# The selective scan rebuilt: state groups outside, half of the products turned on TensorE, the rest shared between VectorE and GpSimd

## Chip, cores and metric

The program runs on one core of one Trainium2 chip. The metric is the device time of one execution in microseconds (us). A core has TensorE (matrix products), VectorE, ScalarE and GpSimd, each working through its own list of instructions, and queues that issue transfers (here SyncE's and ScalarE's).

## The reference, cut to what matters

Two layers: a Mamba mixer over 4096 positions, an adapter with selected experts, attention, and a second expert layer. The change touches only the recurrence of the mixer: 512 channels with 16 states each.

```python
deltaA = jnp.exp(jnp.einsum('bld,dn->bldn', delta, A))
dBu = jnp.einsum('bld,bln,bld->bldn', delta, Bm, u)
def step(state, inp):
    dA_t, dBu_t, C_t = inp
    state = dA_t * state + dBu_t
    y_t = jnp.einsum('bdn,bn->bd', state, C_t)
    return (state, y_t)
...
y = ys.transpose(1, 0, 2) + u * D_param
y = y * jax.nn.silu(z)
```

So for each channel d, state n and position l three things are made besides the recurrence itself: the decay exp(delta·A), the input product delta·u·B, and after it the product of state and C, summed over the 16 states.

## The kernel before

`build` runs ten stages one after the other, each between barriers; `mixer_scan` (line 312) is the second. A tile of the scan has 128 channels on the partitions and 512 positions (`TC`) on the free axis. The 4096 positions are 8 chunks; the 512 channels are 4 blocks d; the 16 states are 4 groups g of `GN` = 4. A chunk is therefore 16 *tiles* q, each one block and one group: four states, 128x2048 numbers. Before, the block is the outer index and the group the inner one (`d, g = divmod(q, NG)`).

Each tile takes these steps, every engine in the order of its own loop, with semaphores between them:

- GpSimd makes `du` = delta·u once per block (line 402), ScalarE copies it into PSUM (`p_du`, line 451).
- The input product du·B for four states goes into `h`: on VectorE (line 510) for the groups 0, 1 and 2, on GpSimd (line 411) for group 3. B and C, which are equal for all channels, come from DRAM spread over the 128 partitions (`rep`, eight loads of 1 MB in a chunk, issued on ScalarE's queue).
- ScalarE makes the decay of one state, exp(delta·A), into one of four PSUM banks (`p_dA`, line 464).
- VectorE scans one state after the other along the 512 positions (line 517), in place in `h`; ScalarE copies the last column away as the next chunk's start (line 456).
- GpSimd multiplies the four scanned states by C into `hC` (line 421), for every tile.
- TensorE adds the four of them into `p_y` by products with the identity (line 555), after u·D (line 552). VectorE multiplies the finished block by the gate into `yz` (line 528), which goes back to DRAM.

`h` and `hC` are rings of four tiles: a tile's product may be written when the tile four before it has been multiplied by C. The chunks are loops of the program (`Fori`), apart from the first and the last.

## Time and profile before

| | us |
|---|---|
| three runs, median (lowest to highest) | 3661.36 (3658.6 to 3666.03) |
| the profiled execution, whole time | 3667.78 |
| its span, first to last instruction | 3665.8 |
| mean granted TensorE clock in the span | 0.909 of full speed |
| scan: first product on VectorE / last gate product, starts | 254.13 / 1190.12 |

Durations in the text are those of the profiled execution. Its whole time lies 2.0 us above its span and 6.4 us above the median. A granted clock of 1.00 is 2.4 GHz and of 0.50 is 1.2 GHz. VectorE starts an instruction while the one before it drains, so the step from one start to the next is less than the length that a row gives.

### The profile page before, as it was taken

What the parts mean: (1) busy time and instruction counts of PE and PEld (TensorE: products, weight loads), DVE (VectorE), ACT (ScalarE), POOL (GpSimd) and SP (SyncE); (2) the same over time, 40 slices, a digit from 0 to 9 for tenths busy, and PEclk for the clock granted to TensorE, in tenths of its full rate; (3) what the DMA queues carried; (4) which work ended last, traced back from release to release, by engine and by line L of the source; (5) the groups of instructions that cost most, each with busy time, mean ns of one, the idle gap of its engine ahead of it and who ended that gap; (6) DMA issues with size and microseconds to landing.
All of it is one profiled execution on the core that took longest, in us unless ns stands there. A gap on an engine that the chain in (4) does not pass through costs nothing. (4 is left out here: it accounts for less than half of the span.)

```text
span 3665.8 us, 45726 instructions
## 1 busy us (share of the span) xinstructions
PE 2977.5 (81%) x13432; PEld 1246.5 (34%) x13433; DVE 2743.4 (75%) x4989; ACT 1863.1 (51%) x3761; POOL 1081.6 (30%) x876
## 2 busy tenths in 40 slices
PE   8846666766657779999999999999999998729993
PEld 3312222222222645322333332333332322616662
DVE  6758899999998446898889988898886754523335
ACT  6753444444433114556776777777777766202221
POOL 0007878988788104310002100101000012240003
PEclk9867888888888889999999999999999999759997
DMA  3253555344650415400011000100000000641113
GB/s 152 106 143 91 123 126 112 95 96 120 126 122 24 154 37 154 109 12 7 7 34 32 13 7 22 38 13 13 11 11 2 2 4 14 235 155 32 32 33 102
DMA packets 184602, 249.44 MB, mean 68 GB/s; under 512 B 35074, under 2 KB 112132, under 8 KB 184052
## 3 DMA queue, kind: packets, MB, share of 16 engines
q1 hardware_dynamic: 148356, 166.77, 15.6%
q10 hardware_dynamic: 29568, 58.72, 7.7%
q0 software_dynamic: 6512, 21.89, 1.7%
q8 instruction: 85, 1.39, 0.2%
q14 instruction: 81, 0.66, 0.1%
HBM read 173.27 MB, written 73.66 MB: 67 GB/s over the span
## 5 line engine op out<-in xcount | busy, mean ns | idle before, releaser
L1411 ACT ACTIVATE xt<-s_p 128x512 f32<-128x512 f32 (+3 forms) x2304 | 1115.1, 582 | 482.5 <-PE s_p L1307 480.8
L1433 DVE TENSOR_REDUCE s_mx<-s_p 128x1 f32<-128x512 f32 x1792 | 1096.8, 681 | 168.4 <-PE s_p L1296 168.1
L1296 PE MATMUL s_p<-s_ks,s_qs 96*128 96x512 bf16 (+3 forms) x2304 | 821.2, 365 | 37.6 <-DVE s_mx L1433 29.0
L555 PE MATMUL s_p_y<-s_hC,ident 128*128 128x512 f32 x1024 | 559.9, 699 | 354.7 <-POOL s_hC L421 354.3
L1307 PE MATMUL s_p<-s_qs,s_ks 99*128 99x512 bf16 (+3 forms) x2304 | 821.0, 365 | 20.0 <-ACT xt L1411 10.6
L517 DVE TENSOR_TENSOR_SCAN s_h<-s_p_dA,s_state,s_h 128x512 f32<-128x512 f32 x512 | 615.0, 1264 | 40.4 <-POOL s_h L411 29.6
L421 POOL TENSOR_TENSOR s_hC<-s_h,s_rep 128x2048 f32<-128x2048 f32 x128 | 577.1, 4517 | 100.5 <-DVE s_h L517 55.1
L1262 POOL TENSOR_SCALAR_AFFINE_SELECT xt<-xt 128x128 f32<-128x128 f32 x512 | 150.8, 294 | 1445.2 <-ACT xt L1411 1420.4
L464 ACT ACTIVATE s_p_dA<-s_delta,s_A 128x512 f32<-128x512 f32 x512 | 346.4, 688 | 367.5 <-DVE s_h L517 365.8
L1326 PE MATMUL s_p_oT<-xt,s_v 128*17 128x512 f32 (+3 forms) x4608 | 516.0, 564 | 0.0
L555 PEld LDWEIGHTS s_p_y<-s_hC,ident 128*128 128x128 f32 x1024 | 218.4, 224 | 695.9 <-POOL s_hC L421 455.7
L1296 PEld LDWEIGHTS s_p<-s_ks,s_qs 96*128 96x128 bf16 x2304 | 223.1, 97 | 527.3 <-DVE s_mx L1433 301.7
L1307 PEld LDWEIGHTS s_p<-s_qs,s_ks 99*128 99x128 bf16 x2304 | 222.2, 97 | 342.4 <-ACT xt L1411 232.7
L1428 DVE CUSTOM_DVE_ANT_0 s_p<-s_p,s_mask 128x128 f32<-128x128 f32 (+3 forms) x512 | 235.6, 523 | 84.4 <-PE s_p L1296 83.7
L510 DVE TENSOR_TENSOR s_h<-s_p_du,s_rep 128x2048 f32<-128x2048 f32 x96 | 217.7, 2268 | 55.1 <-ACT s_p_du L451 34.6
L1326 PEld LDWEIGHTS s_p_oT<-xt,s_v 128*17 128x17 f32 x4608 | 106.9, 97 | 253.3 <-issue 146.4
L2002 ACT COPY expert_in<-s_p_h 128x512 f32<-128x512 f32 x39 | 22.9, 586 | 298.4 <-PE s_p_h L1951 298.4
L411 POOL TENSOR_TENSOR s_h<-s_du,s_rep 128x2048 f32<-128x2048 f32 x32 | 144.6, 4519 | 68.2 <-DMA s_rep<-bc 68.2
L1951 PE MATMUL s_p_h<-w,expert_in 128*128 x312 | 148.8, 600 | 0.5 <-issue 0.5
L1969 PE MATMUL s_p_y<-w,expert_in 128*128 x624 | 144.2, 383 | 1.1 <-ACT expert_in L2010 1.1
...
L176 PE MATMUL s_p_proj<-s_xT,s_w_in 128*128 (+1 forms) x256 | 123.8, 646 | 9.5 <-DMA s_w_dt<-in_w_dt 9.5
...
## 6 DMA issues: line engine op xcount, KB each, us to landing
s_rep<-bc ACTq DMA_DIRECT2D x56, 1024.0 KB, 21.1
...
```

What stands on the lines that cost most here:

```text
L421: pool.tensor_tensor(hC[q % RA][:], h[q % RH][:], rep[:, 1, g * GN:(g + 1) * GN, :], ALU.mult).then_inc(hc_ready, 1)
L464: nc.scalar.activation(p_dA[(q * GN + n) % RD][:], delta[:, d, :], ACT.Exp, scale=A[:, d, g * GN + n:g * GN + n + 1]).then_inc(da_ready, 1)
L510: nc.vector.tensor_tensor(hb[:], p_du[d % RU][:].to_broadcast([P, GN, TC]), rep[:, 0, g * GN:(g + 1) * GN, :], ALU.mult).then_inc(dbu_read ...
L517: nc.vector.tensor_tensor_scan(hb[:, n, :], p_dA[k % RD][:], hb[:, n, :], state[:, d, at:at + 1], ALU.mult, ALU.add).then_inc(scanned, 1)
L555: mm = nc.tensor.matmul(p_y[d % 2][:], ident[:], hC[q % RA][:, n, :], start=False, stop=g == NG - 1 and n == GN - 1)
L1262: pool.affine_select(out=pt[j % RPQ][:, hh, x * P:(x + 1) * P], in_=pt[j % RPQ][:, hh, x * P:(x + 1) * P], compare_op=ALU.is_ge, fill=0.0, ...
L1296: mm = nc.tensor.matmul(p[:, 0:w], qs[0:SR, q_slot(ph), hh * TC + i * P:hh * TC + (i + 1) * P], ks[0:SR, k_slot(G, kc), hh * TC:hh * TC + ...
L1307: nc.tensor.matmul(p_2[k % R2B][:, off:TC], ks[0:SR + 3, k_slot(G, g), hh * TC + x * P:hh * TC + (x + 1) * P], qs[0:SR + 3, q_slot(ph), hh ...
L1326: mm = nc.tensor.matmul(p_oT[hh * 32:hh * 32 + VC, off:TC], v[:, 4 * g + x, G * GH + hh, :], pt[j % RPQ][:, hh, off:TC], start=g == 0 and ...
L1411: nc.scalar.activation(pt[j % RPQ][:, hh, off:TC], p_2[k % R2B][:, off:TC], ACT.Exp, scale=DH ** -0.5).then_inc(exp_ready, 1)
L1428: nc.vector.tensor_tensor_reduce(out=p_1[n % R1B][:, 0:w], in0=p_1[n % R1B][:, 0:w], in1=mask1[:, TC - w:TC], scale=1.0, scalar=NEG, op0=A ...
L1433: nc.vector.reduce_max(mx[:, ph % 2, hh * 4 + i, kc:kc + 1], p_1[n % R1B][:, 0:w], AXX).then_inc(s1_taken, 1)
```

## The change

`mixer_scan` is written anew; all other stages keep their text. The 16 tiles of a chunk now run with the group outside and the block inside (`g, d = divmod(q, ND)`), and all 128 tiles T are written out without a loop. The input product has three makers: VectorE for q 0 to 3, GpSimd for q 8 to 11, and TensorE with ScalarE for the groups 1 and 3 (q 4 to 7 and 12 to 15). For these, `du` is turned once a chunk so that positions lie on the partitions (`turn_du`, `take_du`); there B is one number per partition, so ScalarE multiplies by it as a scale (`make`, sixteen instructions of 128x512 for a group, all four blocks at once), and TensorE turns each state back into PSUM (`turn_back`, four transposes for each state of each tile), where the scan reads it. The decay of such a tile lies in SBUF (`dA`) instead. B is spread over the partitions only for two groups, C as before, so a chunk has six loads of 1 MB instead of eight, on SyncE's queue.

```diff
-    RH, RA, RD, RU = 4, 4, 4, 2
-    POOL_G = (3,)
...
+    NT = NC * Q
+    RH, RA, RD, RC, RB = 4, 3, 3, 2, 2
+    LAG = 3
+    B_G = [0, 2]
+    PE_G = [1, 3]
+    POOL_Q = (8, 9, 10, 11)
...
+    MAKE = {0: (0, 0), 1: (0, 1), 2: (0, 2), 3: (0, 3), 8: (1, 0), 9: (1, 1), 10: (1, 2), 11: (1, 3)}
...
+    def of(T):
+        c, q = divmod(T, Q)
+        g, d = divmod(q, ND)
+        return c, q, g, d
+
+    def kind(T):
+        q = T % Q
+        return "PE" if q // ND in PE_G else "POOL" if q in POOL_Q else "DVE"
...
+        duT = m.sb("s2_duT", [P, JT, ND * P])
+        dubT = m.sb("s2_dubT", [P, GN, JT, ND * P])
+        dA = [m.sb(f"s2_dA{i}", [P, TC]) for i in range(RD)]
...
+        p_op = [m.ps(f"s2_p_op{i}", [P, TC]) for i in range(RD)]
+        p_m = m.ps("s2_p_m", [P, 1, TC])
+        p_y = [m.ps(f"s2_p_y{i}", [P, TC]) for i in range(ND)]
...
+                for T in range(NT):
+                    c, q, g, d = of(T)
+                    if g == 0 and c + 1 < NC:
+                        sp.wait_ge(d_done, c * ND + d + 1)
+                        load_inputs(c + 1, d)
...
+                    if T >= 1 and (T - 1) % ND == ND - 1:
+                        i = (T - 1) // ND + RC
+                        if i < NC * NG:
+                            sp.wait_ge(hc_ready, T)
+                            load_c(i)
...
+                    pool.wait_ge(du_in[d], 32 * (c + 1))
+                    if c:
+                        pool.wait_ge(turned, c * NTAKE)
+                        pool.wait_ge(du_copied, sum(T < c * Q for T in DVE_AT))
+                    pool.tensor_tensor(du[:, d, :], delta[c % 2][:, d, :], u[:, d, :], ALU.mult).then_inc(du_ready, 1)
...
+                def product(T):
+                    c, q, g, d = of(T)
+                    i = c * len(B_G) + B_G.index(g)
+                    if T >= RH:
+                        pool.wait_ge(state_ready, T - RH + 1)
+                        pool.wait_ge(hc_ready, T - RH + 1)
+                    pool.wait_ge(du_ready, c * ND + d + 1)
+                    pool.wait_ge(b_in[i % RB], 16 * (i // RB + 1))
+                    pool.tensor_tensor(h[T % RH][:], du[:, d:d + 1, :].to_broadcast([P, GN, TC]),
+                                       rep_b[i % RB][:], ALU.mult).then_inc(pool_dbu, 1)
...
+                for T in range(NT):
+                    c, q, g, d = of(T)
+                    i = T // ND
...
+                        pool.wait_ge(c_in[i % RC], 16 * (i // RC + 1))
+                    pool.wait_ge(scanned, (T + 1) * GN)
+                    if T >= RA:
+                        pool.wait_ge(sum_done, T - RA + 1)
+                    pool.tensor_tensor(hC[T % RA][:], h[T % RH][:], rep_c[i % RC][:], ALU.mult).then_inc(hc_ready, 1)
+                    if 9 <= q < 9 + ND and c + 1 < NC:
+                        delta_u(c + 1, q - 9)
+                    if T + 3 in POOL_AT:
+                        product(T + 3)
...
+                def take_du(c, t):
+                    act.wait_ge(turned, c * NTAKE + t + 2)
+                    nc.scalar.copy(duT[:, t, :], p_m[:, 0, :]).then_inc(turned_taken, 1)
+
+                def copy_du(T):
+
+                    c, q, g, d = of(T)
+                    n = DVE_AT.index(T)
+                    act.wait_ge(du_ready, c * ND + d + 1)
+                    act.wait_ge(turned_taken, (c + 1) * NTAKE)
+                    if n:
+                        act.wait_ge(dbu_ready, n)
+                    nc.scalar.copy(p_m[:, 0, :], du[:, d, :]).then_inc(du_copied, 1)
+
+                def make(c, i, n):
+
+                    last = (c * len(PE_G) + i) * ND * GN
+                    if last:
+                        act.wait_ge(back_mm, last - GN + n + 1)
+                    act.wait_ge(turned_taken, (c + 1) * NTAKE)
+                    at = PE_G[i] * GN + n
+                    for t in range(JT):
+                        mul = nc.scalar.activation(dubT[:, n, t, :], duT[:, t, :], ACT.Copy, scale=bT[:, t, at:at + 1])
+                    mul.then_inc(made, 1)
...
+                for T in range(NT):
+                    c, q, g, d = of(T)
+                    if q == 0 or g == 0:
+                        act.wait_ge(du_in[d], 32 * (c + 1))
+                    for n in range(GN):
+                        k = T * GN + n
+                        wait_scans(act, k - RD + 1)
+                        to = dA if kind(T) == "PE" else p_op
+                        nc.scalar.activation(to[k % RD][:], delta[c % 2][:, d, :], ACT.Exp,
+                                             scale=A[:, d, g * GN + n:g * GN + n + 1]).then_inc(da_ready, 1)
+                    if q in MAKE:
+                        make(c, *MAKE[q])
+                    if T:
+                        keep_state(T - 1)
+                    if c + 1 < NC:
+                        if q == 13:
+                            take_rows(c + 1)
+                        elif q in (14, 15):
+                            take_du(c + 1, 2 * (q - 14))
+                            take_du(c + 1, 2 * (q - 14) + 1)
+                    if T + 1 in DVE_AT:
+                        copy_du(T + 1)
...
+                for T in range(NT):
+                    c, q, g, d = of(T)
+                    hb = h[T % RH]
+                    if kind(T) == "POOL":
+                        dve.wait_ge(pool_dbu, POOL_AT.index(T) + 1)
+                    elif T >= RH:
+                        dve.wait_ge(state_ready, T - RH + 1)
+                        dve.wait_ge(hc_ready, T - RH + 1)
+                    if kind(T) == "DVE":
+                        n, i = DVE_AT.index(T), c * len(B_G) + B_G.index(g)
+                        dve.wait_ge(du_copied, n + 1)
+                        dve.wait_ge(b_in[i % RB], 16 * (i // RB + 1))
+                        nc.vector.tensor_tensor(hb[:], p_m[:].to_broadcast([P, GN, TC]), rep_b[i % RB][:],
+                                                ALU.mult).then_inc(dbu_ready, 1)
+                        dve.wait_ge(dbu_ready, n + 1)
+                    for n in range(GN):
+                        k = T * GN + n
+                        at = g * GN + n
+                        dve.wait_ge(da_ready, k + 1)
+                        if kind(T) == "PE":
+                            dve.wait_ge(back_mm, PE_AT.index(T) * GN + n + 1)
+                            first, second = dA[k % RD], p_op[k % RD][:]
+                        else:
+                            first, second = p_op[k % RD], hb[:, n, :]
+                        nc.vector.tensor_tensor_scan(hb[:, n, :], first[:], second, state[:, d, at:at + 1],
+                                                     ALU.mult, ALU.add).then_inc(scanned, 1)
+                    if T >= Q and q < ND:
+                        epilogue(c - 1, q)
...
+                def turn_du(c, t):
+                    pe.wait_ge(turned_taken, c * NTAKE + t + 1)
+                    pe.wait_ge(du_ready, (c + 1) * ND)
+                    for d in range(ND):
+                        tr = pe.transpose(p_m[:, 0, d * P:(d + 1) * P], du[:, d, t * P:(t + 1) * P], ident[:])
+                    tr.then_inc(turned, 1)
+
+                def turn_back(T, n):
+
+                    c, q, g, d = of(T)
+                    k = T * GN + n
+                    pe.wait_ge(made, (c * len(PE_G) + PE_G.index(g)) * GN + n + 1)
+                    wait_scans(pe, k - RD + 1)
+                    for t in range(JT):
+                        tr = pe.transpose(p_op[k % RD][:, t * P:(t + 1) * P], dubT[:, n, t, d * P:(d + 1) * P], ident[:])
+                    tr.then_inc(back_mm, 1)
...
+                def add_state(T, n):
+
+                    c, q, g, d = of(T)
+                    if g == 0 and n == 0:
+                        if c:
+                            pe.wait_ge(yz_ready, (c - 1) * ND + d + 1)
+                        pe.wait_ge(du_in[d], 32 * (c + 1))
+                        pe.wait_ge(du_ready, c * ND + d + 1)
+                        nc.tensor.matmul(p_y[d][:], diag[:, d, :], u[:, d, :], start=True, stop=False).then_inc(d_done, 1)
+                    pe.wait_ge(hc_ready, T + 1)
+                    mm = nc.tensor.matmul(p_y[d][:], ident[:], hC[T % RA][:, n, :],
+                                          start=False, stop=g == NG - 1 and n == GN - 1)
+                    if n == GN - 1:
+                        mm.then_inc(sum_done, 1)
...
+                for T in range(NT + LAG):
+                    c, q, g, d = of(T)
                     for n in range(GN):
...
+                        if T < NT and kind(T) == "PE":
+                            turn_back(T, n)
+                        if T >= LAG:
+                            add_state(T - LAG, n)
+                        if T < NT and c + 1 < NC:
+                            if q == 13 and n == 0:
+                                turn_rows(c + 1)
+                            elif q in (14, 15) and n in (0, 2):
+                                turn_du(c + 1, 2 * (q - 14) + n // 2)
```

Three places show how the order of instructions moves. In these rows ISA and REGISTER_ALU are waits and the arithmetic of the loop, SCALAR_TENSOR_TENSOR is the scan, and the line numbers of the second listing of each place are those of the changed kernel. The first place is GpSimd's, from the second group of a chunk on. `hC` is the product with C, `h` the input product, `du` is delta·u; digits are buffer numbers. Before, in the loop over chunks:

```order
L421 TENSOR_TENSOR s2_hC0<-s2_h0,s2_rep 128x2048
L406 REGISTER_ALU
L408 ISA
L411 TENSOR_TENSOR s2_h3<-s2_du,s2_rep 128x2048
L419 REGISTER_ALU
L420 REGISTER_ALU
L421 TENSOR_TENSOR s2_hC1<-s2_h1,s2_rep 128x2048
L400 ISA
L401 REGISTER_ALU
L402 TENSOR_TENSOR s2_du<-s2_delta,s2_u 128x512
```

and now, in chunk 0 from q 4 to q 10:

```order
L487 TENSOR_TENSOR s2_hC1<-s2_h0,s2_rep_c1 128x2048
L487 TENSOR_TENSOR s2_hC2<-s2_h1,s2_rep_c1 128x2048
L474 TENSOR_TENSOR s2_h0<-s2_du,s2_rep_b1 128x2048
L487 TENSOR_TENSOR s2_hC0<-s2_h2,s2_rep_c1 128x2048
L474 TENSOR_TENSOR s2_h1<-s2_du,s2_rep_b1 128x2048
L487 TENSOR_TENSOR s2_hC1<-s2_h3,s2_rep_c1 128x2048
L474 TENSOR_TENSOR s2_h2<-s2_du,s2_rep_b1 128x2048
L487 TENSOR_TENSOR s2_hC2<-s2_h0,s2_rep_c0 128x2048
L474 TENSOR_TENSOR s2_h3<-s2_du,s2_rep_b1 128x2048
L487 TENSOR_TENSOR s2_hC0<-s2_h1,s2_rep_c0 128x2048
L464 TENSOR_TENSOR s2_du<-s2_delta1,s2_u 128x512
L487 TENSOR_TENSOR s2_hC1<-s2_h2,s2_rep_c0 128x2048
```

The four input products stood one per block, each three tiles ahead of its use; they now stand together between the C products of q 5 to 8, and the four `du` of the next chunk follow those of q 9 to 12.

The second place is TensorE's, at q 14. `p_y` sums the states, `p_op` takes states turned back, `p_m` takes `du` turned. Before, a chunk was only this:

```order
L552 MATMUL s2_p_y0<-s2_u,s2_diag 128x512
L553 ISA
L555 MATMUL s2_p_y0<-s2_hC0,ident 128x512 x4
L553 REGISTER_ALU
L555 MATMUL s2_p_y0<-s2_hC1,ident 128x512 x4
L553 REGISTER_ALU
L555 MATMUL s2_p_y0<-s2_hC2,ident 128x512 x4
```

and now, from the first state of q 14 (the sums are those of three tiles earlier):

```order
L636 MATMUL s2_p_op0<-ident,s2_dubT 128x128 x4
L649 MATMUL s2_p_y3<-s2_hC0,ident 128x512
L626 MATMUL s2_p_m<-ident,s2_du 128x128 x4
L636 MATMUL s2_p_op1<-ident,s2_dubT 128x128 x4
L649 MATMUL s2_p_y3<-s2_hC0,ident 128x512
L636 MATMUL s2_p_op2<-ident,s2_dubT 128x128 x4
L649 MATMUL s2_p_y3<-s2_hC0,ident 128x512
L626 MATMUL s2_p_m<-ident,s2_du 128x128 x4
L636 MATMUL s2_p_op0<-ident,s2_dubT 128x128 x4
L649 MATMUL s2_p_y3<-s2_hC0,ident 128x512
L636 MATMUL s2_p_op1<-ident,s2_dubT 128x128 x4
```

A sum of one state now follows each turning back, and the turns of the next chunk's `du` stand between them in the same list.

The third place is VectorE's, where a tile with a product of VectorE's own (line 510) is followed by one without. Before, at the groups 2 and 3 of a block:

```order
L510 TENSOR_TENSOR s2_h2<-s2_p_du0,s2_rep 128x2048
L517 SCALAR_TENSOR_TENSOR s2_h2<-s2_p_dA0,s2_state,s2_h2 128x512
L517 SCALAR_TENSOR_TENSOR s2_h2<-s2_p_dA1,s2_state,s2_h2 128x512
L517 SCALAR_TENSOR_TENSOR s2_h2<-s2_p_dA2,s2_state,s2_h2 128x512
L517 SCALAR_TENSOR_TENSOR s2_h2<-s2_p_dA3,s2_state,s2_h2 128x512
L517 SCALAR_TENSOR_TENSOR s2_h3<-s2_p_dA0,s2_state,s2_h3 128x512
```

and now, at q 3 and the first scans of q 4:

```order
L591 TENSOR_TENSOR s2_h3<-s2_p_m,s2_rep_b0 128x2048
L603 SCALAR_TENSOR_TENSOR s2_h3<-s2_p_op0,s2_state,s2_h3 128x512
L603 SCALAR_TENSOR_TENSOR s2_h3<-s2_p_op1,s2_state,s2_h3 128x512
L603 SCALAR_TENSOR_TENSOR s2_h3<-s2_p_op2,s2_state,s2_h3 128x512
L603 SCALAR_TENSOR_TENSOR s2_h3<-s2_p_op0,s2_state,s2_h3 128x512
L603 SCALAR_TENSOR_TENSOR s2_h0<-s2_dA1,s2_state,s2_p_op1 128x512
L603 SCALAR_TENSOR_TENSOR s2_h0<-s2_dA2,s2_state,s2_p_op2 128x512
L603 SCALAR_TENSOR_TENSOR s2_h0<-s2_dA0,s2_state,s2_p_op0 128x512
```

A tile of group 1 has no product on VectorE any more; its scans take the decay from SBUF (`dA`) and the product from PSUM (`p_op`).

## Rows read from the trace of the kernel before

**Rows 1.** Busy time by engine, 420 to 1140 us: length, busy us (instructions), granted clock.
```profile
420.00:1140.00 720.00, 465.92 (x873) 183.14 (x871) 667.98 (x508) 301.43 (x534) 602.78 (x153) 0.84 0.47 105
```

**Rows 2.** Groups of instructions of the scan: busy us, mean ns; idle before, releaser.
```profile
L421 POOL TENSOR_TENSOR s_hC<-s_h,s_rep 128x2048 f32<-128x2048 f32 x128 | 577.1, 4517 | 100.5 <-DVE s_h L517 55.1 <-DMA s_rep<-bc 45.1
...
L464 ACT ACTIVATE s_p_dA<-s_delta,s_A 128x512 f32<-128x512 f32 x512 | 346.4, 688 | 367.5 <-DVE s_h L517 365.8 <-issue 1.6
...
L411 POOL TENSOR_TENSOR s_h<-s_du,s_rep 128x2048 f32<-128x2048 f32 x32 | 144.6, 4519 | 68.2 <-DMA s_rep<-bc 68.2
...
L451 ACT COPY s_p_du<-s_du 128x512 f32<-128x512 f32 x32 | 18.8, 588 | 116.3 <-POOL s_du L402 116.3
```

**Rows 3.** Timeline of VectorE: start us, length us, instruction, idle before it in brackets.
```profile
254.13 2.29 DVE L510 TENSOR_TENSOR s_h<-s_p_du,s_rep 128x2048 f32<-128x2048 f32 x1 [9.75 <-issue]
...
278.82 2.29 DVE L510 TENSOR_TENSOR s_h<-s_p_du,s_rep 128x2048 f32<-128x2048 f32 x1 [10.54 <-DMA s_rep<-bc]
...
418.54 2.29 DVE L510 TENSOR_TENSOR s_h<-s_p_du,s_rep 128x2048 f32<-128x2048 f32 x1 [1.64 <-ACT s_p_du L451]
...
1101.74 2.29 DVE L510 TENSOR_TENSOR s_h<-s_p_du,s_rep 128x2048 f32<-128x2048 f32 x1 [1.56 <-ACT s_p_du L451]
...
1123.10 0.67 DVE L528 TENSOR_TENSOR s_yz<-s_p_y,s_sz 128x512 f32<-128x512 f32 x1
...
1123.68 4.80 DVE L517 TENSOR_TENSOR_SCAN s_h<-s_p_dA,s_state,s_h 128x512 f32<-128x512 f32 x4
...
1128.40 2.27 DVE L510 TENSOR_TENSOR s_h<-s_p_du,s_rep 128x2048 f32<-128x2048 f32 x1
...
1135.51 2.26 DVE L510 TENSOR_TENSOR s_h<-s_p_du,s_rep 128x2048 f32<-128x2048 f32 x1
...
1149.73 0.67 DVE L528 TENSOR_TENSOR s_yz<-s_p_y,s_sz 128x512 f32<-128x512 f32 x1
...
1190.12 0.69 DVE L528 TENSOR_TENSOR s_yz<-s_p_y,s_sz 128x512 f32<-128x512 f32 x1 [8.38 <-PE s_p_y L555]
```

**Rows 4.** Timeline of GpSimd in the scan, without a wait between them.
```profile
783.68 1.27 POOL L402 TENSOR_TENSOR s_du<-s_delta,s_u 128x512 f32<-128x512 f32 x1
784.90 13.49 POOL L421 TENSOR_TENSOR s_hC<-s_h,s_rep 128x2048 f32<-128x2048 f32 x3
798.36 4.52 POOL L411 TENSOR_TENSOR s_h<-s_du,s_rep 128x2048 f32<-128x2048 f32 x1
```

**Rows 5.** Timeline of TensorE in the scan: the state sums.
```profile
570.94 3.70 PE L555 MATMUL s_p_y<-s_hC,ident 128*128 128x512 f32 x8
...
579.88 5.16 PE L555 MATMUL s_p_y<-s_hC,ident 128*128 128x512 f32 x8 [5.24 <-POOL s_hC L421]
...
606.34 9.39 PE L555 MATMUL s_p_y<-s_hC,ident 128*128 128x512 f32 x16 [5.24 <-POOL s_hC L421]
```

**Rows 6.** Timeline of TensorE in the experts: transposes between float32 matmuls.
```profile
3305.21 0.60 PE L1961 MATMUL s_p_t<-ident,expert_in 128*128 128x128 f32 x4
3305.64 1.88 PE L1951 MATMUL s_p_h<-w,expert_in 128*128 x4
3307.36 0.60 PE L1961 MATMUL s_p_t<-ident,expert_in 128*128 128x128 f32 x4
```

**Rows 7.** Timeline of TensorE in the attention's output stage: transposes, then matmuls.
```profile
3149.88 1.97 PE L1598 MATMUL s_p_u<-ident,s_ya 128*128 128x128 f32 x8 [2.92 <-DMA s_ya<-att]
3151.64 1.76 PE L1619 MATMUL s_p_t<-ident,s7a_norm 128*128 128x128 f32 x8
3153.24 3.64 PE L1610 MATMUL s_p_o<-s_w_o,s_yT 128*128 128x256 f32 x16
```

**Rows 8.** TensorE busy and granted clock in two windows of that stretch.
```profile
3150.00:3152.50 2.50, 2.50 (x12) 0.50 1.05 398
...
3153.50:3156.00 2.50, 2.50 (x13) 1.00 1.04 395
```

**Rows 9.** Page, transfers: out and in, queue, count, KB each, median us from issue to landing.
```profile
s_rep<-bc ACTq DMA_DIRECT2D x56, 1024.0 KB, 21.1
```

More of the change, by code:

```diff
@@ new lines, in mixer_scan @@
+        b_in = [S(f"b_in{i}") for i in range(RB)]
+        c_in = [S(f"c_in{i}") for i in range(RC)]
+        du_ready, du_copied, turned, turned_taken = S("du_ready"), S("du_copied"), S("turned"), S("turned_taken")
+        made, back_mm, da_ready = S("made"), S("back_mm"), S("da_ready")
+        dbu_ready, pool_dbu, scanned = S("dbu_ready"), S("pool_dbu"), S("scanned")
+        zeroed, state_ready = S("zeroed"), S("state_ready")
+        hc_ready, sum_done, d_done, yz_ready = S("hc_ready"), S("sum_done"), S("d_done"), S("yz_ready")
@@ L365, in mixer_scan, with wait_scans @@
+        yz_out = [S(f"yz_out{i}") for i in range(2)]
+        def wait_scans(eng, n):
+            if n > 0:
+                eng.wait_ge(scanned, n)
         with nc.Block() as block:
@@ new lines, in _ @@
+                load_rows(0)
+                load_b(0)
+                load_c(0)
+                for d in range(ND):
+                    load_gate(0, d)
+                load_b(1)
+                load_c(1)
+                for T in range(NT):
[3 more added lines that the diff above has]
+                        load_inputs(c + 1, d)
+                    if q == 5 and c + 1 < NC:
+                        sp.wait_ge(turned, (c + 1) * NTAKE)
+                        load_rows(c + 1)
+                    if d == ND - 1 and g in B_G:
+                        i = c * len(B_G) + B_G.index(g) + RB
+                        if i < NC * len(B_G):
+                            n_dve = sum(x <= T for x in DVE_AT)
+                            n_pool = sum(x <= T for x in POOL_AT)
+                            sp.wait_ge(dbu_ready, n_dve)
+                            if n_pool:
+                                sp.wait_ge(pool_dbu, n_pool)
+                            load_b(i)
+                    if T >= 1 and (T - 1) % ND == ND - 1:
[3 more added lines that the diff above has]
+                            load_c(i)
+                    if g == 0 and c:
@@ L414, in chunk @@
-                def chunk(c, last):
-                    for q in range(Q):
-                        d, g = divmod(q, NG)
-                        if d == 0:
-                            pool.wait_ge(rep_in["C", g], c * 16 + 16)
-                        pool.wait_ge(scanned, c * (Q * GN) + (RD + (q + 1) * GN))
-                        pool.wait_ge(sum_done, c * Q + (q + 1))
-                        pool.tensor_tensor(hC[q % RA][:], h[q % RH][:], rep[:, 1, g * GN:(g + 1) * GN, :],
-                                           ALU.mult).then_inc(hc_ready, 1)
-                        if g == 1 and d < ND - 1:
-                            delta_u(c, d + 1)
-                        elif g == 1 and not last:
-                            delta_u(c + 1, 0)
-                        if (q + 3) % NG in POOL_G and q + 3 < Q:
-                            product(c, q + 3)
@@ L535, in _ @@
+                dve.wait_ge(zeroed, 1)
                 dve.wait_ge(vec_in, 16)
@@ L559, in chunk, with turn_rows @@
-                def chunk(c, last):
-                    for q in range(Q):
-                        add_states(c, q)
-                pe.sem_inc(sum_done, SUM0)
-                pe.wait_ge(diag_ready, ND)
-                with pe.Fori(0, NC - 1) as c:
-                    chunk(c, False)
-                chunk(NC - 1, True)
+                def turn_rows(c):
+                    pe.wait_ge(rows_in, 16 * (c + 1))
+                    before = sum(T < c * Q for T in DVE_AT)
+                    if before:
+                        pe.wait_ge(dbu_ready, before)
+                    for t in range(JT):
+                        tr = pe.transpose(p_m[:, 0, t * NS:(t + 1) * NS], b_rows[:, t * P:(t + 1) * P],
+                                          ident[0:NS, 0:NS])
+                    tr.then_inc(turned, 1)
@@ new lines, in _ @@
+                pe.wait_ge(diag_ready, ND)
+                turn_rows(0)
+                for t in range(JT):
+                    turn_du(0, t)
+                for T in range(NT + LAG):
+                    c, q, g, d = of(T)
+                    for n in range(GN):
+                        if T < NT and kind(T) == "PE":
[7 more added lines that the diff above has]
+                                turn_du(c + 1, 2 * (q - 14) + n // 2)
```

217 lines of the change are left out of this document (63 added, 154 removed).

## The prediction

> **What bounds the kernel now.** I read the busy times by stretch first, since shares over the whole span mix ten stages. In the steady part of the scan VectorE is busy 668.0 of 720 us (93%), GpSimd 602.8 (84%), TensorE 465.9, ScalarE 301.4, at a granted clock of 0.84 [rows 1]. So VectorE sets the pace there, GpSimd is close behind it, and TensorE's share is part clock. VectorE's timeline gives its unit: from gate product to gate product one block (four tiles) takes 1149.73 - 1123.10 = 26.63 us, in which nothing waits; a tile with its own product takes 1135.51 - 1128.40 = 7.11, four scans 1128.40 - 1123.68 = 4.72, so 2.39 goes to the product, and a gate product takes 0.58 [rows 3]. Four blocks are 106.5. The round of one chunk is longer: (1101.74 - 418.54) / 6 = 113.9 [rows 3]. The missing 7.4 us are waits at the chunk's edge, where GpSimd stands idle for loads of B (68.2 us in all before line 411 [rows 2]) and VectorE for GpSimd or a copy. The scan's work on VectorE begins at 254.13 and ends at 1190.12 + 0.69 = 1190.8.
>
> GpSimd's own list has few gaps to give: three C products take 798.36 - 784.90 = 13.46, so 4.49 each, an input product the same, a `du` 784.90 - 783.68 = 1.22 [rows 4]. It makes 32 input products in 8 chunks [rows 2], so four of sixteen already; the change leaves it 16 + 4 products and four `du` a chunk, 94.7 us. Only their places move.
>
> **What the change removes.** Eight of VectorE's twelve products: 8 x 2.39 = 19.1 us a round; VectorE needs 16 x 4.72 + 4 x 2.39 + 4 x 0.58 = 87.4. Were the list of one engine the bound, the round would be GpSimd's 94.7. It is not, because VectorE and GpSimd now lean on each other by turns, and rings of four tiles hold little. I therefore follow the round in four pieces, each led by one engine.
>
> *q 0 to 3, VectorE:* four tiles with product and gate product, 4 x (7.11 + 0.58) = 30.8. GpSimd has only 18.0 to do here and waits for the scans. ScalarE's new work is covered: after a tile's first scan it makes the fourth decay (0.69 [rows 2]), four scaled copies, the small state copy and the `du` copy (0.59 [rows 2]); the scaled copies are not in the trace; by the nearest rows, 0.59 for a copy and 0.69 for an exponential, four are 2.4 to 2.8. Together 3.7 to 4.1 and the state copy, against three scans and a gate product, 4.1. I take the lower; without cover it costs 0.2 a tile, 0.8 a round.
>
> *q 4 and 5, TensorE:* a state turned back is four transposes, and in the experts the next matmul starts 0.43 after the first of four [rows 6]; four 512-column float32 matmuls, two per sum, take 3307.36 - 3305.64 = 1.72, so a sum costs 0.86 [rows 6]. A tile is 4 x (0.43 + 0.86) = 5.16, and 0.86 more for u·D of the tile three before, which falls on q 3 to 6: 6.02. That is above VectorE's 4.72: TensorE leads. Two tiles without the last sum are 11.2; it starts two scans (2.4) before q 3 ends, and a last scan with its handover adds 1.5: 10.3. But before q 4 TensorE idles 3 us or so between sums. After an idle of 5.24 eight sums' matmuls took 5.16 instead of 3.70, and sixteen 9.39, some 2.3 more than twice 3.70 less the overlap of their ends, 0.3 [rows 5]. I take +1.2, between 0 and 2.3: 11.5. That scans read SBUF and PSUM swapped is not in the trace; between the step of 1.18 (a quarter of 4.72) and a full length of 1.26 (4.80 less three steps) it hides behind TensorE here.
>
> *C product of q 5 to the last `du`, GpSimd:* eight C products (q 5 to 12), four input products, four `du`: 12 x 4.49 + 4 x 1.22 = 58.8, without a gap, since VectorE needs only 4.7 to 5.2 a tile and waits for GpSimd's products at q 9 to 11. Then comes the new wait: `turn_du` stands in TensorE's list inside q 14 and wants all four `du` of the next chunk, the last of which follows the C product of q 12. Behind it wait the turnings back of q 14, so VectorE too.
>
> *From that `du` to the last scan of q 15, TensorE:* seven states turned back, four turns of `du` (11 x 0.43) and six sums (5.2): 9.9; with handover and a last scan 11.4. TensorE comes out of a wait of several us, so its clock is low as in the bursts above: +1.5 to +2.4 [rows 5]; I take +1.9: 13.3.
>
> The round: 30.8 + 11.5 + 58.8 + 13.3 = 114.4, between 111.3 (no loss by the clock, lower bounds) and 117 (upper bounds, uncovered copies). Before it is 113.9: nearly the same. What GpSimd waits in q 0 to 3 and VectorE in q 9 to 14 eats the 19.1.
>
> **The two ends.** Before, the first product starts at 254.13 and the fifth load of B and C lets VectorE go on at 278.82 [rows 3]: about 4 MB in 24.7, 6.2 us a MB; the first chunk loses some 25 us to such waits. Now one product needs all inputs (2 MB), four turns and one load. Inputs: 254.13 plus a quarter MB, 255.7; a `du` 1.2; four turns of four transposes at the low clock, eight of which took 1.97 [rows 7], with a copy each, 4 x 1.6; a copy: 264, between 258 and 270. The following loads have a tile's time and more each. The last chunk has no `du` and no turns: 30.8 + 11.5 + 53.9 (twelve of GpSimd's) + 13.5 (C products of q 13 to 15) + 5.2 (sums, gate) = 114.9. End: 264 + 7 x 114.4 + 114.9 = 1179.7, against 1190.8: 11 us less. On the profiled execution's 3667.8 that gives 3656.7; the median of the runs lies 6.4 lower: 3650.
>
> Loads are costed at nothing. A load of C is issued when the C products two groups before are done; the tightest is group 2's, which stands on SyncE's queue behind the wait for u·D of block 3 (TensorE's q 6, some 42 us into a round) and is wanted at about 69: 27 us, where a load landed in 21.1 amid bursts of six or eight [rows 9]. If that cover fails GpSimd waits, a few us a round.
>
> **Rivals.** *Full clock:* if TensorE stays at 2.4 GHz in its two pieces, the round is 111.2 and the end 264 + 779 + 114 = 1157: 3628. For it: TensorE has more to do than before. Against: both pieces follow a wait. 17%.
>
> *Half clock (slower):* in the turned groups a third of TensorE's time is transposes. In the attention's output stage sixteen transposes ran at 0.50 from 3149.88 with nothing else; from 3153.5 the clock is 1.00, and the matmuls start at 3153.24 at the full rate, 16 in 3.64 [rows 7, 8]. So transposes did raise it. The Trainium skill, "TensorE: Matmul & The Clock Gate", section "Part 4: PE-mode transpose", says that the full clock doesn't engage for transposes, which don't count as busy in the same way; this trace shows otherwise. If the clock nevertheless stayed low in the turned groups, the pieces led by TensorE would double, 9.9 and 11.4 more, and GpSimd would wait 4 for q 6 and 7: a round of 136.6 and a last chunk of 126, so 1346 and 3817. It decides from a round of 116 on (1190.8 = 264 + 7 x 116 + 115), that is 3 us more at the low clock than I count. 8%.
>
> *Handovers (slower):* each turned state passes ScalarE, TensorE and VectorE in rings of three. If a handover costs 0.3 us more than I count on the 16 states of q 4, 5, 14 and 15, the round is 119 and the time 3686; it decides at 0.1. For it: a wait on two semaphores is new on those scans. Against: TensorE leads and runs ahead. 20%.
>
> *GpSimd alone:* a round of 94.7, about 3500, if the rings let it run through q 0 to 3. Against: four tiles of store against 13 us of lack. 5%.
>
> **How the numbers follow.** My forecast, 3650, holds 50%; its own range is 3637 to 3661. A measurement of this kernel tells 0.2% (7 us) from no change. Within the forecast two thirds lie beyond that: 0.33, with full clock and GpSimd alone 0.55; a sixth of the whole and a little of the handovers are the same, 0.20; the rest, 0.25, slower. Eight in ten lie between 3615 and 3695: this leaves out GpSimd alone, half clock and the far end of the handovers.
>
> **What would show it.** Rounds of 114 between first products of q 0; GpSimd without a gap from the C product of q 5 to the last `du`, and idle about 3 us before each of q 0 to 3; a wait of VectorE of some 6 us inside q 14; TensorE's clock at 0.50 on entering q 4 and after that wait. Wrong if a C product waits for a load, if the clock stays at 0.50 through q 5 or 15, or if VectorE waits for ScalarE in q 1 to 3.

## The result, and the profile after

The changed kernel takes 3680.73 us (median of 5 runs, 3676.37 to 3682.72), beside 3661.36 for the kernel before: ratio 1.0047, 95% interval 1.0033 to 1.0062, so 0.5% slower. Its profiled execution took 3678.55 (span 3676.8, clock 0.917), 10.8 more than the profiled one of before, which lay 6.4 above its own median. I had forecast 3650.

Busy time, 420 to 1140 us, in the columns of [rows 1]: the window and its length, busy us (instructions) of TensorE, of its weight loads, of VectorE, ScalarE and GpSimd, then the granted clock, the share of the DMA engines and GB/s.
```profile
420.00:1140.00 720.00, 526.69 (x1743) 270.49 (x1742) 544.59 (x439) 414.39 (x735) 577.50 (x147) 0.86 0.35 88
```
VectorE fell from 668.0 to 544.6, as the change means it to, GpSimd changed little, and no engine is as full now as VectorE was. The lost time must be waits. The groups, beside [rows 2]:
```profile
L487 POOL TENSOR_TENSOR s_hC<-s_h,s_rep_c 128x2048 f32<-128x2048 f32 x128 | 579.8, 4531 | 192.2 <-DVE s_h L603 192.1
...
L603 DVE TENSOR_TENSOR_SCAN s_h<-s_dA,s_state,s_p_op 128x512 f32<-128x512 f32 x256 | 321.1, 1274 | 100.7 <-PE s_p_op L636 82.8 <-ACT s_dA L547 13.8 <-issue 1.2
L603 DVE TENSOR_TENSOR_SCAN s_h<-s_p_op,s_state,s_h 128x512 f32<-128x512 f32 x256 | 307.5, 1263 | 84.7 <-POOL s_h L474 83.6
...
L521 ACT ACTIVATE s_dubT<-s_duT,s_bT 128x512 f32<-128x512 f32 x256 | 162.8, 706 | 0.0
```
GpSimd no longer waits for loads; it waits for VectorE's scans, and VectorE for TensorE (82.8) and for GpSimd's products (83.6). VectorE's timeline, beside [rows 3] (a round goes from 491.34 to 610.57):
```profile
260.62 2.29 DVE L591 TENSOR_TENSOR s_h<-s_p_m,s_rep_b 128x2048 f32<-128x2048 f32 x1 [15.80 <-ACT s_p_m L511]
...
373.91 2.27 DVE L591 TENSOR_TENSOR s_h<-s_p_m,s_rep_b 128x2048 f32<-128x2048 f32 x1
...
491.34 2.27 DVE L591 TENSOR_TENSOR s_h<-s_p_m,s_rep_b 128x2048 f32<-128x2048 f32 x1
...
526.60 0.69 DVE L571 TENSOR_TENSOR s_yz<-s_p_y,s_sz 128x512 f32<-128x512 f32 x1 [5.28 <-DMA yz<-s_yz]
527.21 5.96 DVE L603 TENSOR_TENSOR_SCAN s_h<-s_dA,s_state,s_p_op 128x512 f32<-128x512 f32 x5
...
599.31 1.28 DVE L603 TENSOR_TENSOR_SCAN s_h<-s_dA,s_state,s_p_op 128x512 f32<-128x512 f32 x1 [7.38 <-PE s_p_op L636]
...
610.57 2.27 DVE L591 TENSOR_TENSOR s_h<-s_p_m,s_rep_b 128x2048 f32<-128x2048 f32 x1
...
1088.42 2.27 DVE L591 TENSOR_TENSOR s_h<-s_p_m,s_rep_b 128x2048 f32<-128x2048 f32 x1
...
1203.78 0.69 DVE L571 TENSOR_TENSOR s_yz<-s_p_y,s_sz 128x512 f32<-128x512 f32 x1 [2.74 <-PE s_p_y L649]
```
The wait at 526.60 is the one that nothing in my prediction speaks of: the gate product of block 3 waits for a *store* of `yz`. It comes once in each of six rounds, so the waits between 300 and 1150 us show it as (total, times, longest):
```profile
DVE s_yz L571 <- DMA yz<-s_yz: 32.0, 6, 5.4
```
Who makes that store late is read from two more timelines, TensorE's and that of SyncE's queue:
```profile
501.03 1.02 PE L647 MATMUL s_p_y<-s_u,s_diag 128*128 128x512 f32 x2
503.17 3.70 PE L649 MATMUL s_p_y<-s_hC,ident 128*128 128x512 f32 x8 [1.11 <-POOL s_hC L487]
519.11 1.08 PE L636 MATMUL s_p_op<-ident,s_dubT 128*128 128x128 f32 x4 [12.24 <-DVE s_h L603]
519.99 1.91 PE L647 MATMUL s_p_y<-s_u,s_diag 128*128 128x512 f32 x2
```
```profile
503.43 0.50 SPq L414 DMA_DIRECT2D yz<-s_yz  x1
503.97 0.58 SPq L394 DMA_DIRECT2D s_sz<-sz  x1
521.94 0.33 SPq L390 DMA_DIRECT2D s_delta<-delta  x1
522.31 0.43 SPq L391 DMA_DIRECT2D s_u<-u  x1
522.78 0.43 SPq L414 DMA_DIRECT2D yz<-s_yz  x1
```
Read backwards: `yz` has two buffers, so block 3's gate product needs block 1's store to have landed. That store was issued at 522.78, although block 1 was gated at some 506, and 3.8 later the gate product of block 3 starts. In SyncE's list it stands behind the wait for u·D of block 1 (line 647), and in TensorE's list that product stands behind the first turned state of q 4, which waits for a scan of q 3. TensorE idles 12.24 us there with u·D ready to go. Last, GpSimd's timeline at the two edges of its piece, beside [rows 4]:
```profile
538.46 4.53 POOL L487 TENSOR_TENSOR s_hC<-s_h,s_rep_c 128x2048 f32<-128x2048 f32 x1 [1.80 <-DVE s_h L603]
...
595.85 1.27 POOL L464 TENSOR_TENSOR s_du<-s_delta,s_u 128x512 f32<-128x512 f32 x1
597.07 4.54 POOL L487 TENSOR_TENSOR s_hC<-s_h,s_rep_c 128x2048 f32<-128x2048 f32 x1
```

**The round in its four pieces** (us). The first boundary is where the fourth gate product starts or could start, so that 0.6 of the prediction's first piece counts in the second; the others are the C product of q 5, the C product behind the last `du`, and the next round's first product.

| | q 0-3 | q 4, 5 | GpSimd | rest | round |
|---|---|---|---|---|---|
| prediction | 30.2 | 12.1 | 58.8 | 13.3 | 114.4 |
| changed kernel, 491.34 on | 30.0 | 17.1 | 58.6 | 13.5 | 119.2 |
| four buffers of yz, 725.46 on | 29.9 | 13.1 | 58.6 | 14.5 | 116.1 |
| and the clock held, 705.82 on | 29.9 | 10.8 | 58.6 | 11.7 | 110.9 |

Three pieces came as forecast within 0.2; all of the miss in a round lies in q 4 and 5. The rows of the two other kernels stand with their experiments.

### The profile page after: what moved, and what is told of

Its sections match the earlier page's. It is cut to its first block and busy times, and to the rows that moved or that the text cites. A ratio compares the mean times of both kernels' runs of the same rounds, so it can differ in the third digit from the quotient of the medians.

```text
span 3676.8 us, 47212 instructions
## 1 busy us (share of the span) xinstructions
PE 3080.9 (84%) x14616; PEld 1369.7 (37%) x14617; DVE 2618.2 (71%) x4925; ACT 2029.3 (55%) x4056; POOL 1081.0 (29%) x876
## 5 line engine op out<-in xcount | busy, mean ns | idle before, releaser
L487 POOL TENSOR_TENSOR s_hC<-s_h,s_rep_c 128x2048 f32<-128x2048 f32 x128 | 579.8, 4531 | 192.2 <-DVE s_h L603 192.1
L649 PE MATMUL s_p_y<-s_hC,ident 128*128 128x512 f32 x1024 | 541.4, 651 | 92.3 <-POOL s_hC L487 92.3
L603 DVE TENSOR_TENSOR_SCAN s_h<-s_dA,s_state,s_p_op 128x512 f32<-128x512 f32 x256 | 321.1, 1274 | 100.7 <-PE s_p_op L636 82.8
L603 DVE TENSOR_TENSOR_SCAN s_h<-s_p_op,s_state,s_h 128x512 f32<-128x512 f32 x256 | 307.5, 1263 | 84.7 <-POOL s_h L474 83.6
L649 PEld LDWEIGHTS s_p_y<-s_hC,ident 128*128 128x128 f32 x1024 | 193.0, 209 | 267.9 <-issue 144.8
L636 PE MATMUL s_p_op<-ident,s_dubT 128*128 128x128 f32 x1024 | 166.3, 288 | 126.8 <-DVE s_h L603 126.8
L547 ACT ACTIVATE s_dA<-s_delta,s_A 128x512 f32<-128x512 f32 x256 | 180.6, 720 | 151.2 <-DVE s_h L603 151.2
L547 ACT ACTIVATE s_p_op<-s_delta,s_A 128x512 f32<-128x512 f32 x256 | 167.7, 681 | 160.1 <-DVE s_h L603 160.1
L636 PEld LDWEIGHTS s_p_op<-ident,s_dubT 128*128 128x128 f32 x1024 | 134.9, 150 | 260.4 <-issue 260.1
L521 ACT ACTIVATE s_dubT<-s_duT,s_bT 128x512 f32<-128x512 f32 x256 | 162.8, 706 | 0.0
```

Of the source, the lines that this page charges most:

```text
L487: pool.tensor_tensor(hC[T % RA][:], h[T % RH][:], rep_c[i % RC][:], ALU.mult).then_inc(hc_ready, 1)
L521: mul = nc.scalar.activation(dubT[:, n, t, :], duT[:, t, :], ACT.Copy, scale=bT[:, t, at:at + 1])
L547: nc.scalar.activation(to[k % RD][:], delta[c % 2][:, d, :], ACT.Exp, scale=A[:, d, g * GN + n:g * GN + n + 1]).then_inc(da_ready, 1)
L603: nc.vector.tensor_tensor_scan(hb[:, n, :], first[:], second, state[:, d, at:at + 1], ALU.mult, ALU.add).then_inc(scanned, 1)
L636: tr = pe.transpose(p_op[k % RD][:, t * P:(t + 1) * P], dubT[:, n, t, d * P:(d + 1) * P], ident[:])
L649: mm = nc.tensor.matmul(p_y[d][:], ident[:], hC[T % RA][:, n, :], start=False, stop=g == NG - 1 and n == GN - 1)
```

## The experiments

All were timed against the kernel before on the same chip (medians of before 3662.2 to 3666.2). The ratios are to it; the changed kernel's is 1.0047. The round of the changed kernel is 119.4 in its later chunks.

**Four buffers of yz.**
```diff
-        yz = [m.sb(f"s2_yz{i}", [P, TC]) for i in range(2)]
+        yz = [m.sb(f"s2_yz{i}", [P, TC]) for i in range(4)]
...
-                    if n >= 2:
-                        dve.wait_ge(yz_out[n % 2], 16 * (n // 2))
+                    if n >= 4:
+                        dve.wait_ge(yz_out[n % 4], 16 * (n // 4))
```


> Four buffers of yz instead of two; the lists of all engines stay as they are. Store chain (my theory: the changed kernel's loss is VectorE's wait for the store of yz of block 1 ahead of the gate product of block 3, 32.0 us in six rounds): the gate product of block 3 finds a buffer that was stored a chunk ago, the wait is gone, the rounds go from 119.4 to 114 and the median from 3680.7 to 3649 (3643 to 3658), faster than the kernel before by 0.3%. Rival (the store is only the last of several things that are late there; TensorE's turned states of q 4 at the low clock come just as late): the wait before the gate product goes, as much appears before the scans of q 4 and 5, and the median stays at 3675 to 3685.

Measured: 3663.04, ratio 0.9995 (0.9987 to 1.0004). The wait is gone and the round is 116.1. VectorE's and GpSimd's timelines:
```profile
725.46 2.27 DVE L591 TENSOR_TENSOR s_h<-s_p_m,s_rep_b 128x2048 f32<-128x2048 f32 x1
...
755.36 0.67 DVE L571 TENSOR_TENSOR s_yz<-s_p_y,s_sz 128x512 f32<-128x512 f32 x1
756.03 1.28 DVE L603 TENSOR_TENSOR_SCAN s_h<-s_dA,s_state,s_p_op 128x512 f32<-128x512 f32 x1
758.41 5.20 DVE L603 TENSOR_TENSOR_SCAN s_h<-s_dA,s_state,s_p_op 128x512 f32<-128x512 f32 x4 [1.10 <-PE s_p_op L636]
...
841.52 2.27 DVE L591 TENSOR_TENSOR s_h<-s_p_m,s_rep_b 128x2048 f32<-128x2048 f32 x1
```
```profile
768.41 4.53 POOL L487 TENSOR_TENSOR s_hC<-s_h,s_rep_c 128x2048 f32<-128x2048 f32 x1 [1.46 <-DVE s_h L603]
...
827.02 4.55 POOL L487 TENSOR_TENSOR s_hC<-s_h,s_rep_c 128x2048 f32<-128x2048 f32 x1
```
So neither theory came out whole: the store chain is real and was what made the kernel slower than before (0.52% of ratio, 19 us; between the profiled executions the scan's end moves by 14.1, from 1204.5 to 1190.4), but 5.3 of wait were worth 3.3 a round. The first round, which has no wait for a store, took 115.9 instead of 113.3; why was not tried apart. While VectorE waited for the store, TensorE filled the three banks of `p_op`: behind the wait five scans run without a pause (527.21 above); without it the second scan already waits 1.10 for TensorE. And the rest of the round took 14.5 instead of 13.5, at a lower clock. Both point at TensorE's clock, which the run with the clock held below tests.

**Store first in SyncE's list.** The store and the gate load of a block stand ahead of the wait for u·D, with two buffers:
```diff
+                    if g == 0 and c:
+                        store(c - 1, d)
+                        load_gate(c, d)
                     if g == 0 and c + 1 < NC:
                         sp.wait_ge(d_done, c * ND + d + 1)
                         load_inputs(c + 1, d)
...
-                    if g == 0 and c:
-                        store(c - 1, d)
-                        load_gate(c, d)
```


> Two buffers of yz as in the changed kernel, but in SyncE's list the store and the gate load of a block stand ahead of the wait for u·D instead of behind it. Store chain by SyncE's list (my theory): the store of block 1 goes out right after its gate product, some 15 us earlier, lands long before block 3 asks, and the median is that of the kernel with four buffers, 3649 (3643 to 3658). If instead the store itself is slow (3.8 us from issue to landing, behind the large loads of B and C), or two buffers are too few in any order, part of the wait stays: 3660 to 3680.

Measured: 3662.40, 0.9990 (0.9982 to 0.9999), rounds of 114.5 to 116.2, and no wait for a store is left. The median lies in the range of the two rivals, but their condition, that part of the wait stays, doesn't hold. The time is the same as with four buffers: the order was at fault; two buffers do, and the transfer itself (3.6 us from issue to landing here, 3.8 in the changed kernel) is not what is late.

**u·D early in TensorE's list.** `add_d` is u·D with its waits, taken out of `add_state`; one of them is for the gate product of the same block in the chunk before, which frees `p_y`.
```diff
                     for n in range(GN):
+                        if T < NT and 1 <= q <= ND and n == 0:
+                            add_d(c, q - 1)
                         if T < NT and kind(T) == "PE":
                             turn_back(T, n)
```


> SyncE's list and the two buffers stay; TensorE's u·D of block d is moved to step q = d+1, ahead of the turning back of that step, instead of step q = d+3 behind the turned state. Store chain by TensorE's list (my theory): u·D of block 1 no longer stands behind a turned state that waits for scan 2 of q 3, so SyncE passes its wait at about 15 us into a round instead of 30, the store is out in time and the wait is gone: 3646 (3638 to 3658), a little below the two other cures because q 4 to 6 also lose one sum each at TensorE (0.86 each at 2.4 GHz, where TensorE leads in q 4 and 5). Rival (the clock or the sums at q 4 are what is late): 3670 to 3685.

Measured: 3661.54, 0.9989 (0.9980 to 0.9998), rounds of 113.2 to 116.4: the chain can be cut at its third link too (1.0 of wait for stores is left, in two rounds, instead of 32.0). The median is 3.5 above the upper end of what I expected of the store chain. The sums that TensorE no longer makes in q 4 to 6 did shorten its step: the C products of q 4 and 5 start 768.41 - 762.42 = 5.99 apart in the kernel with four buffers and 762.69 - 757.55 = 5.14 in this run. But the entry into q 4 got slower, and that is this edit's own doing. u·D of block 3 now stands ahead of the first turned state of q 4, and it waits for the gate product that VectorE has just made. TensorE's timeline and VectorE's:
```profile
748.89 1.28 PE L644 MATMUL s_p_y<-s_u,s_diag 128*128 128x512 f32 x2 [3.06 <-DVE s_yz L571]
749.97 1.06 PE L636 MATMUL s_p_op<-ident,s_dubT 128*128 128x128 f32 x4
```
```profile
635.71 5.14 DVE L603 TENSOR_TENSOR_SCAN s_h<-s_dA,s_state,s_p_op 128x512 f32<-128x512 f32 x4 [1.75 <-PE s_p_op L636]
...
748.17 0.67 DVE L571 TENSOR_TENSOR s_yz<-s_p_y,s_sz 128x512 f32<-128x512 f32 x1
751.16 1.28 DVE L603 TENSOR_TENSOR_SCAN s_h<-s_dA,s_state,s_p_op 128x512 f32<-128x512 f32 x1 [2.32 <-PE s_p_op L636]
```
VectorE waits 1.75 there in most rounds, and 2.32 and then 1.10 in the round of 748.17, where the clock is low on top of that (0.69 from 750 to 755). The wait of 1.75 comes back in the rounds of all later kernels with u·D early. What it is worth to make u·D of block 3 elsewhere was not tried.

**du early as well.** u·D early, two buffers of `du`, and GpSimd makes it behind q 2 to 5:
```diff
-                    if 9 <= q < 9 + ND and c + 1 < NC:
-                        delta_u(c + 1, q - 9)
+                    if 2 <= q < 2 + ND and c + 1 < NC:
+                        delta_u(c + 1, q - 2)
```


> As the kernel with u·D early, and du has two buffers, so that GpSimd makes du of the next chunk behind the C products of q 2 to 5 instead of 9 to 12. It tests the two later pieces of the prediction: that GpSimd's list from the C product of q 5 on (58.7 us measured, 3.7 of it du) and then TensorE's wait for the last du (5.87 us idle at TensorE, 7.4 at VectorE in q 14) set the rest of the round. If so, the wait at q 14 goes, and a round falls from 114 to 103 to 107: 7 x 7 to 7 x 11 less, a median of 3570 to 3600. Rival (GpSimd's list of 94.7 us with its waits in q 0 to 3 holds the round anyway, and the wait only moves to q 0 or q 15): 3630 to 3650, no better than the kernel with u·D early.

Measured: 3619.66, 0.9876 (0.9862 to 0.9890), rounds of 107.7 to 111.5. Both pieces set the round, as the prediction has it, but the gain is 5.8 a round (766.6 for seven instead of 807.5), not the 7 to 11 that I expected, and the median lies above that range and below the rival's. The wait at q 14 went, and what ends the round now is TensorE's own step: GpSimd's last C products wait for scans every 6.06 us,
```profile
777.72 17.95 POOL L487 TENSOR_TENSOR s_hC<-s_h,s_rep_c 128x2048 f32<-128x2048 f32 x4
796.60 4.54 POOL L487 TENSOR_TENSOR s_hC<-s_h,s_rep_c 128x2048 f32<-128x2048 f32 x1 [0.93 <-DVE s_h L603]
802.67 4.53 POOL L487 TENSOR_TENSOR s_hC<-s_h,s_rep_c 128x2048 f32<-128x2048 f32 x1 [1.52 <-DVE s_h L603]
```
and four turned states with their sums and two turns of `du` are 4 x (0.43 + 0.86) + 2 x 0.43 = 6.02.

**The clock held.** Four buffers of `yz`, and sums of zeros where TensorE idles: `fill(n)` adds n products of the identity with a tile of zeros to the open sum `p_y[0]`, so the result stays the same.
```diff
+                        if T < NT and q == 4 and n == 0:
+                            fill(12)
...
+                                if q == 14 and n == 0:
+                                    fill(5)
```


> The kernel with four buffers of yz (round 116.1, median 3663.0), and TensorE adds zeros where it idles: 12 sums of a tile of zeros ahead of q 4 and 5 ahead of the turned du of q 14, each into an open sum of block 0, so that the result stays the same. It takes only the low clock out of the two pieces that the prediction gives to TensorE. Clock (my theory for what was left of the miss: q 4 and 5 took 13.0 where I forecast 11.5, the stretch behind the last du 14.5 where I forecast 13.3): the granted clock stays at 1.00 there, the pieces fall to my sums without a loss by the clock, 10.3 and 11.4, a round to 110 to 112, the median to 3625 to 3642. Rival (handovers between ScalarE, TensorE and VectorE make these pieces, at either clock): the clock is 1.00 and the pieces stay within 1 us of 13.0 and 14.5: 3652 to 3663.

Measured: 3630.85, 0.9908 (0.9893 to 0.9923), rounds of 110.8 to 112.7, most of them 111.0. The pieces are read from VectorE's timeline and GpSimd's, in which the line numbers are those of this kernel:
```profile
705.82 2.27 DVE L593 TENSOR_TENSOR s_h<-s_p_m,s_rep_b 128x2048 f32<-128x2048 f32 x1
...
735.71 0.66 DVE L572 TENSOR_TENSOR s_yz<-s_p_y,s_sz 128x512 f32<-128x512 f32 x1
...
816.76 2.26 DVE L593 TENSOR_TENSOR s_h<-s_p_m,s_rep_b 128x2048 f32<-128x2048 f32 x1
```
```profile
746.48 4.53 POOL L488 TENSOR_TENSOR s_hC<-s_h,s_rep_c 128x2048 f32<-128x2048 f32 x1 [0.62 <-DVE s_h L605]
...
805.11 4.54 POOL L488 TENSOR_TENSOR s_hC<-s_h,s_rep_c 128x2048 f32<-128x2048 f32 x1
```
The windows of q 4 and 5 and of the rest, first of the kernel with four buffers, then of this one (columns as in [rows 1]):
```profile
755.00:760.00 5.00, 5.00 (x16) 2.58 (x15) 3.87 (x5) 3.14 (x8) 4.48 (x1) 0.71 0.44 125
...
827.00:832.00 5.00, 4.75 (x15) 3.52 (x16) 1.42 (x2) 0.59 (x1) 4.58 (x2) 0.50 0.21 45
```
```profile
733.00:746.00 13.00, 12.41 (x55) 7.27 (x56) 12.77 (x12) 9.64 (x17) 9.09 (x2) 1.00 0.51 161
805.00:816.00 11.00, 10.70 (x58) 7.25 (x59) 8.11 (x7) 5.28 (x10) 9.18 (x3) 1.00 0.05 13
```
The same lists with more work for TensorE are 32 us faster. With the clock at 1.00 the pieces are 10.8 and 11.7, and my sums without a loss by the clock were 10.9 (10.3 and the 0.6) and 11.4. Handovers cost at most 0.3 more than the sums count; the clock cost 13.1 - 10.8 = 2.3 and 14.5 - 11.7 = 2.8.

**Turns only.** Four buffers, and only ahead of the turned `du`, 40 transposes of the identity, whose result nothing reads:
```diff
+                                if q == 14 and n == 0:
+                                    fill_turned(c + 1, 40)
```


> The kernel with four buffers of yz (round 116.1, median 3663.0), and only in the wait ahead of the turned du of q 14 TensorE gets work: 40 transposes of the identity, no other matmul. It tells whether transposes alone hold the clock, as the prediction read from the attention's output against the Trainium skill, "TensorE: Matmul & The Clock Gate", section "Part 4: PE-mode transpose". If they do: the stretch behind the last du falls from 14.5 to 11.7, as it did with sums of zeros, q 4 and 5 keep 13.0, a round is 113.3 and the median 3640 to 3648. If transposes don't count for the clock: it is 0.50 behind the 40 transposes all the same, the stretch stays at 14.5 and the median at 3658 to 3666.

Measured: 3643.73, 0.9952 (0.9938 to 0.9965), rounds of 112.3 to 114.0. TensorE's timeline, and the granted clock of the next two stretches:
```profile
808.08 4.53 PE L657 MATMUL s_p_m<-ident 128*128 128x128 f32 x40
813.25 0.63 PE L626 MATMUL s_p_m<-ident,s_du 128*128 128x128 f32 x4 [0.64 <-POOL s_du L464]
```
```profile
813.00:818.00 5.00, 4.75 (x26) 3.24 (x27) 3.11 (x3) 1.64 (x3) 4.58 (x2) 1.00 0.17 39
818.00:824.50 6.50, 6.50 (x34) 4.19 (x33) 5.56 (x5) 4.19 (x9) 4.54 (x1) 1.00 0.00 0
```
Behind 40 transposes and nothing else in that wait the clock is 1.00, where it was 0.50 without them (827 to 832 us above), and the rest of the round takes 11.6, as with sums of zeros. The rule of the Trainium skill that the prediction weighed as "half clock" ("TensorE: Matmul & The Clock Gate", section "Part 4: PE-mode transpose"), by which the full clock doesn't engage for transposes, doesn't hold in this kernel, and the measurement decides.

**Products given back to VectorE.** The kernel with `du` early; `POOL_Q = (9, 11)`, then `(11,)`:

> The kernel with u·D early and two buffers of du (round about 109.5, median 3619.7), with two of GpSimd's four input products (q 8 and 10) given back to VectorE. If GpSimd's list from the C product of q 5 on is what sets the middle of a round (my theory: VectorE waits 4.1 before each of q 8 to 11 there), it falls from 55 to 46 while VectorE's 2.3 each lie in its waits: a round of 102 to 105, a median of 3570 to 3590. Rival (TensorE or the rings hold the middle as well): 3605 to 3620.

> As the run before, but three products back (q 8 to 10), GpSimd keeps one. Then VectorE's own list is 98.8 (8 tiles of 4.81, 8 of 5.20, 7 products of 2.29, 4 gate products of 0.67) and some 7 of waits for TensorE: a round of 105 to 106, 1 to 2 more than with two products back. If GpSimd still led with two, this one is faster than it by 2 to 4 a round.

Measured: 3558.41 (0.9707, 0.9694 to 0.9720) with two back, at 102.4 a round; 3574.86 (0.9749, 0.9736 to 0.9763) with three, at about 104. VectorE's timeline in q 9, with `du` early and then with two products back:
```profile
759.91 4.81 DVE L603 TENSOR_TENSOR_SCAN s_h<-s_p_op,s_state,s_h 128x512 f32<-128x512 f32 x4 [4.14 <-POOL s_h L474]
```
```profile
930.91 4.81 DVE L603 TENSOR_TENSOR_SCAN s_h<-s_p_op,s_state,s_h 128x512 f32<-128x512 f32 x4 [0.46 <-ACT s_p_op L547]
```
GpSimd's list set the middle of the round. With two back VectorE no longer waits for it there, so a third only lengthens VectorE's own list. The time with two is below my range, which by its sum took 4.5 to 7.5 off each of seven rounds and nothing off the rest. Between the profiled executions the seven rounds fell by 53.7 in all, as the first took only 98.5, the last chunk fell from 114.7 to 110.7, and the first product came 1.8 earlier.

**Two back and the clock held ahead of q 12.** The same with `fill(5)` at q 12:

> The fastest run so far (u·D early, two buffers of du, products of q 8 and 10 on VectorE; round 102.4, median 3558.4), and five sums of zeros at TensorE ahead of q 12, where it idles 5.2 and then works at 0.50 for some 5 us. If the clock costs there what it cost in the other two places (2.4 and 2.8 a round), a round falls to 100 and the median to 3536 to 3547. If VectorE hardly waits for TensorE there (its waits in q 12 and 13 add up to about 2): 3550 to 3558.

Measured: 3548.18, 0.9690 (0.9677 to 0.9703), a round of about 100. The round fell by 2.4, as forecast for a cost of the clock there: it is 1.00 from 926 to 952 us, where it was 0.50 from 945.5 to 952 without the zeros. The median lies 1 above the forecast range. The interval overlaps that of the run with two back, so by the ratios the gain over it isn't clear of noise; in the profiled executions the scan ends 16.8 earlier (1066.8 and 1083.5). By its ratio this is the fastest version, 3.1% faster than the kernel before.

## Why the prediction was wrong

**What held.** The change does to VectorE what it says, and the round is indeed led by one engine at a time. q 0 to 3: 30.0 for 30.2, with GpSimd idle 2.56 to 3.11 before each, and ScalarE's copies (706 ns) covered: VectorE waited for them 0.19 to 0.28 before q 1 to 3 of the first chunk, and not after. I had named such waits as a sign of being wrong; they stayed in that chunk and cost 0.75 in all. GpSimd's piece: 58.6 for 58.8, without a gap. The rest: 13.5 for 13.3, VectorE's wait in q 14 7.38 where I said some 6. The first product came at 260.62 for 264, the last chunk took 116.1 for 114.9. TensorE's clock was 0.50 where I said. Loads were hidden, as costed.

**The step that failed** is the piece "q 4 and 5, TensorE" (11.5, in the table 12.1), together with "Loads are costed at nothing": the sum has no term for a wait for a store. I asked of SyncE's list only when loads come, not when stores go. I had seen that a load of C stands there behind u·D of block 3, and not that the store of `yz` of block 1 stands behind u·D of block 1, which waits in TensorE's list behind the first turned state. The piece took 17.1; of the 5.0 too much, 4.0 went with the store's wait (17.1 to 13.1), and 1.0 is the clock's. Three cuts of the chain, at the buffers, in SyncE's list and in TensorE's, each gave back 19 to 21 us by the ratios (1.0047 to 0.9995, 0.9990 and 0.9989), so this is shown, and it is what turned a tie into a loss: without it the kernel stands at 0.9995 to 0.9989 of the one before.

**The term that was too small** is the clock's. I took 1.2 at q 4 and 1.9 behind the last `du`; held at 1.00 they turned out to be 2.3 and 2.8 once the store is out of the way, the first at the upper end of what I allowed from [rows 5] (0 to 2.3), the second above it (1.5 to 2.4). That is 2.0 a round, 14 in seven, and so about the distance from my 3650 to the 3663 of the kernel without the store's wait. In the changed kernel itself the stretch behind the last `du` lost 13.5 - 11.7 = 1.8, as forecast. The rival "full clock" had the right price (a round of 111.2 and 3628 forecast, 111.0 and 3630.85 measured with the clock held) but didn't occur by itself. "Handovers" named a round of 119 and 3686, close to what came, but by luck: with the clock held no such cost is left in the pieces. "Half clock" lies on the slow side too, and the clock rose in both groups; the slower rival that I lacked was a wait of VectorE for a store.

**By the sum:** the scan ends at 1204.5 and not 1179.7. The first product is 3.4 earlier, the seven rounds (260.62 to 1088.42) take 827.8 instead of 800.8, the last chunk 1.2 more: -3.4 + 27.0 + 1.2 = 24.8.

What stays open: the rest of the round took 13.5 in the changed kernel and 14.5 without the store's wait, because the clock rose later behind the wait for `du` (0.50 from 827.2 to 833.0, against 597.1 to 601.0 in the changed kernel); why it did was not tried apart.
